# End of the rotary attention stage: three weight-turn groups stand ahead of the last spread, and the last chunk's first output tile takes its high-part products first

## The chip, the cores and the metric

The kernel runs on one core of one Trainium2 chip. The metric is the device time of one execution in microseconds, the median of three runs. Engines are named as in the profile: PE is TensorE (matmul), PEld its weight load, DVE is VectorE, ACT is ScalarE, POOL is GpSimd, SP is SyncE, which here only issues DMAs.

## The reference

Two layers of cross attention and feed-forward run over x of 2 x 2048 tokens by 512. The change touches the first attention and what is made ready in it for the first feed-forward block:

```python
q = layer_norm(query_sequences, ln_g, ln_b); k, v = ...            # 128 context keys per batch
qh, kh = rope(heads(q @ Wq)), rope(heads(k @ Wk))                   # 16 heads of 64
aw = GROK_SCALE * tanh(qh @ kh^T / 8 / GROK_SCALE)                  # then causal and pad mask
out = (softmax(aw) @ vh) @ Wo ;  x = x + out
...
xq = round(x_norm / scale), scale from max|x_norm| over all tokens  # first feed-forward
gate, up = xq @ whole(w_gate).T, xq @ whole(w_up).T                 # 1408 wide
h = fake_quant(silu(gate) * up) ;  x = x + h @ whole(w_down).T
```

The scale of `xq` needs the greatest absolute value over all tokens, so the feed-forward block can't begin before the last output tile of the attention has been added to x.

## The kernel before, in words

The rotary stage works on 16 chunks of 256 tokens (`NC` = 16), two tiles of 128 rows each. `chunks` lets every engine run `body(n, c, b, b_next)` for n = 0 to 16; body n handles the attention of chunk n and, under "O0" and "O1", the output product of chunk n - 1. Body 16 has only the two output tiles left. Each engine's order of work is what its `body` says, written out by hand; engines meet at counting semaphores (`wait_ge` and `then_inc`).

A chunk has four units of four heads (`UNITS` = 4, numbered p). For each, PE makes `scores`, ACT takes Tanh and Exp, PE makes `sums` (row sums in `sum_ps`) and `values` (`pv_ps`), and ACT copies the values to `attn`, counted by `raw_ready`. DVE turns the four row sums into reciprocals (L968 to L976, `recip_ready`). `spread(0)` and `spread(1)` (L1098) are small PE products that bring the reciprocals to the layout of `attn`, each into two banks of PSUM; DVE multiplies them in with `weigh(g)` (L926), which frees the bank. ACT rounds each weighed part to `attn_hi` (L761, `attn_hi_ready`) and POOL makes the rest `attn_lo` (L699, `attn_lo_ready`). `output(t)` multiplies one tile by Wo in eight blocks of three products, high by high, high by low, low by high (L1027 to L1029), and DVE adds it to x (`add_out`, L863 in the last body).

`Ahead` holds the whole-number weights of the feed-forward block. SP fetches them at the stage's end (L688, `ahead_rows`, counted by `ahead.loaded`). They have to be transposed: `ahead.turn` (L217) makes one of 12 groups by eight PE transposes (four in groups 5 and 11), ACT's `ahead.take` (L223) copies each from PSUM to `gateT` or `upT`. The six places of PSUM they use (`turn_places`) are the four banks of the scores, then `pv_ps` and `sum_ps`. Groups 0 to 5 (`GROUPS_AHEAD` = 6) stand at the start of body 16 on PE, ahead of `output(0)`; groups 6 to 11 stand behind `output(1)`. After the last tile DVE makes the greatest value over all tokens (L1004, L1006), PE turns it round with one small product (L1172), DVE makes the scales, and the feed-forward stage begins with ACT's `scale_rows` (L1246).

`pe.wait_ge(capped, UNITS * NC)` says that every Tanh has read its scores, so the score banks are free; `pe.wait_ge(raw_ready, UNITS * NC)` says the same of `pv_ps`.

Of the kernel before, what the change touches and what calls it, by code (L numbers as in the profile page):

```python
# [14 lines left out]
P = 128  # L15
# [22 lines left out]
UNITS = H0 // 4  # L38
BLOCKS = HD0 // P
# [229 lines left out]
def rope_attention_stage(nc, io, xres, front_offset, ident, seen, ahead):  # L269
# [7 lines left out]
    NT, NC, CPBA = ROPE_TILES, ROPE_CHUNKS, ROPE_CPB  # L277
    with ExitStack() as stage:
        def sb(name, shape, dt=F32):
            return stage.enter_context(nc.sbuf_tensor("a_" + name, shape, dt))  # L280
# [4 lines left out]
        def sem(name):  # L285
            return stage.enter_context(nc.semaphore("a_" + name))
# [14 lines left out]
        wo_hi, wo_lo = (sb("wo_" + x, [P, BLOCKS, D], F32R) for x in ("hi", "lo"))  # L301
# [19 lines left out]
        bank_full = sem("bank_full")  # L321
# [5 lines left out]
        attn_hi_ready, attn_lo_ready = sem("attn_hi_ready"), sem("attn_lo_ready")  # L327
        q_ready, score_full, capped, exped = sem("q_ready"), sem("score_full"), sem("capped"), sem("exped")
# [291 lines left out]
        attn_hi = nc.alloc_sbuf_tensor_at("a_attn_hi_parts", [P, 2, 2, 2, ROPE_CHUNK], F32R, offset=front_offset + 4 * TPC * ROW)  # L620
        attn_lo = sb("attn_lo_parts", [P, 2, 2, 2, ROPE_CHUNK], F32R)
# [2 lines left out]


        score_banks = score_ps[:].rearrange("p u h c -> p (u h c)").bitcast(BF16).rearrange("p (i c) -> p i c", i=4)
        turn_places = [score_banks[:, i, :] for i in range(4)] + [x[:].rearrange("p a c -> p (a c)").bitcast(BF16) for x in (pv_ps, sum_ps)]

        last_out = ring.use(NC, 0, plan(NC)["O0"])
# [6 lines left out]
        with nc.Block() as block:  # L636
# [383 lines left out]
            def _(pe):  # L1020
# [5 lines left out]
                def parts(out, hi, lo, w_hi, w_lo, first, last):  # L1026
                    nc.tensor.matmul(out, hi, w_hi, start=first, stop=False)  # L1027
                    nc.tensor.matmul(out, hi, w_lo, start=False, stop=False)  # L1028
                    return nc.tensor.matmul(out, lo, w_hi, start=False, stop=last)  # L1029

                def place(h):

                    return h % 2 * 2 + h // 2
# [14 lines left out]
                def probabilities(n, b, p):  # L1048
                    if isinstance(n, int) and n % CPBA == 0:
                        pe.wait_ge(masked, b * UNITS + p + 1)  # L1050
                    else:
                        pe.wait_ge(exped, n * UNITS + p + 1)

                def values(n, b, p):
                    probabilities(n, b, p)
                    if p >= 1 or not isinstance(n, int) or n >= 1:
                        pe.wait_ge(raw_ready, n * UNITS + p)
                    for h in range(4):
                        last = nc.tensor.matmul(pv_ps[h % 2 * DH0:(h % 2 + 1) * DH0, h // 2, :], vals[:, b, 4 * p + h, :],  # L1059
                                                probs[:, p % 2, place(h), :], start=True, stop=True)  # L1060
                    last.then_inc(pv_full, 1)
# [8 lines left out]
                def body(n, c, b, b_next):  # L1070
                    s = plan(n)

                    def begin(what):
                        u = ring.use(n, 0, s[what])
                        who, count = u.reuse
                        pe.wait_ge(freed[who], count)
                        return u.out

                    def sums(p):
                        probabilities(n, b, p)  # L1080
                        if p == 0 and (not isinstance(n, int) or n >= 1):
                            pe.wait_ge(recip_ready, n)
                        for h in range(4):
                            last = nc.tensor.matmul(sum_ps[32 * h:32 * (h + 1), 0, :], sum_to[:, UNITS - 1 - p:UNITS - 1 - p + 32], probs[:, p % 2, place(h), :],
                                                    start=(p == 0), stop=(p == UNITS - 1))
                        last.then_inc(summed, 1)

                    def spread(m):

                        if m == 0:  # L1090
                            pe.wait_ge(recip_ready, n + 1)
                            if isinstance(n, int) and n == 0:
                                pe.wait_ge(pick_ready, 1)
                        out = [begin(f"B{2 * m + i}") for i in range(2)]
                        for i in range(2):
                            for j in range(2):
                                heads = slice(H0 // UNITS * (2 * m + i) + 2 * j, H0 // UNITS * (2 * m + i) + 2 * j + 2)
                                last = nc.tensor.matmul(out[j][:, i, :], pick_heads[:, heads, :].rearrange("p h d -> p (h d)"), recip[:, 1, :], start=True, stop=True)  # L1098
                        last.then_inc(bank_full, 2)

                    def output(t):
                        if t == 0:
                            pe.wait_ge(attn_lo_ready, UNITS * n - 2)
                        out = begin(f"O{t}")
                        tokens = slice(t * P, (t + 1) * P)
                        for k in range(BLOCKS):
                            if t == 0 and k == BLOCKS // 2:
                                pe.wait_ge(attn_lo_ready, UNITS * n)
                            at = (slice(None), k // 4, k // 2 % 2, k % 2, tokens)
                            last = parts(out[:].rearrange("p a c -> p (a c)"), attn_hi[at], attn_lo[at], wo_hi[:, k, :], wo_lo[:, k, :],  # L1110
                                         k == 0, k == BLOCKS - 1)
                        last.then_inc(bank_full, 1)

                    first = isinstance(n, int) and n == 0
                    if "Q2" in s:
                        if not first:
                            project(begin("Q2"), 2)
                        project(begin("Q3"), 3)
                    if first:
                        sums(0)  # L1120
                        scores(n, b, 2)
                    if isinstance(n, int) and n == NC:
                        pe.wait_ge(ahead.loaded, 16)
                        pe.wait_ge(ahead.ident_ready, 1)
                        pe.wait_ge(capped, UNITS * NC)
                        pe.wait_ge(raw_ready, UNITS * NC)
                        for g in range(ahead.GROUPS_AHEAD):
                            ahead.turn(nc, g, turn_places[g])
                    if "O0" in s:
                        output(0)  # L1130
                    if "X0" in s:
                        pe.wait_ge(xn_ready, 1 + NT * (n + 2))
                        turn_x(begin("X0"), 0, xn)
                    if "Q2" in s and not first:
                        sums(0)
                        scores(n, b, 2)
                    if "X0" in s:
                        turn_x(begin("X1"), 1, xn)
                    if "Q2" in s:
                        sums(1)  # L1140
                        scores(n, b, 3)
                        values(n, b, 1)
                        sums(2)
                    if "O0" in s:
                        output(1)
                    if "Q2" in s:
                        sums(3)
                    if "X0" in s:
                        pe.wait_ge(x_lo_ready, 2 * (n + 2))
                        for g in range(2):  # L1150
                            project(begin(f"Q{g}"), g)
                    if "Q2" in s:
                        values(n, b, 2)
                    if "X0" in s:
                        scores(n + 1, b_next, 0)
                    if "Q2" in s:
                        spread(0)
                        values(n, b, 3)
                    if "X0" in s:
                        scores(n + 1, b_next, 1)  # L1160
                    if "Q2" in s:
                        spread(1)
                    if "X0" in s:
                        values(n + 1, b_next, 0)

                chunks(pe, body)
                for g in range(ahead.GROUPS_AHEAD, len(ahead.GROUPS)):
                    pe.wait_ge(ahead.taken, g - len(turn_places) + 1)
# [1590 lines left out]
```

## Time and profile before

| | us |
|---|---|
| median of three runs | 1538.83 |
| lowest, highest | 1538.43, 1538.96 |
| profiled execution, its own time | 1538.38 |
| profiled execution, span from first to last instruction | 1536.6 |
| outside the span | 1.8 |

The profiled execution agrees with the timed ones to 0.03%, so times read from its trace can be held against the median.

### The profile page before, as it was taken

What the parts mean: (1) busy time and instruction counts of PE and PEld (TensorE: products, weight loads), DVE (VectorE), ACT (ScalarE), POOL (GpSimd) and SP (SyncE); (2) the same over time, 40 slices, a digit from 0 to 9 for tenths busy, and PEclk for the clock granted to TensorE, in tenths of its full rate; (3) what the DMA queues carried; (4) which work ended last, traced back from release to release, by engine and by line L of the source; (5) the groups of instructions that cost most, each with busy time, mean ns of one, the idle gap of its engine ahead of it and who ended that gap; (6) DMA issues with size and microseconds to landing.
All of it is one profiled execution on the core that took longest, in us unless ns stands there. A gap on an engine that the chain in (4) does not pass through costs nothing. (4 is left out here: it accounts for less than half of the span.)

```text
span 1536.6 us, 30084 instructions
## 1 busy us (share of the span) xinstructions
PE 1455.9 (95%) x10634; PEld 1074.7 (70%) x10634; DVE 1199.3 (78%) x2402; ACT 882.1 (57%) x2094; POOL 499.8 (33%) x434
## 2 busy tenths in 40 slices
PE   7899999999999999899999989999999977998997
PEld 5677777777777776644443468888888856876885
DVE  5688888897888666688879968888888756787775
ACT  2444444444444443665558648888888865764442
POOL 0122222222222221200004745455554424664333
PEclk9999999999999999999999999999999988999998
DMA  8411111110111101133107510000000007225641
GB/s 305 164 46 44 44 44 44 45 41 14 36 35 44 35 8 76 45 151 151 76 1 293 220 40 3 3 2 3 4 3 4 3 1 274 84 99 187 192 154 60
DMA packets 47807, 118.34 MB, mean 77 GB/s; under 512 B 9422, under 2 KB 15950, under 8 KB 46032
## 3 DMA queue, kind: packets, MB, share of 16 engines
q1 hardware_dynamic: 42016, 100.03, 18.3%
q0 software_dynamic: 5680, 16.85, 2.8%
q8 instruction: 67, 1.10, 0.3%
q14 instruction: 44, 0.36, 0.1%
HBM read 78.90 MB, written 39.80 MB: 77 GB/s over the span
## 5 line engine op out<-in xcount | busy, mean ns | idle before, releaser
L1784 ACT ACTIVATE c_probs<-c_score,c_minus_top 128x128 f32<-128x128 f32 x512 | 183.5, 423 | 3.0 <-DVE c_minus_top L1896 3.0
L1739 POOL TENSOR_TENSOR c_probs<-c_probs,c_recip 128x1024 f32<-128x1024 f32 x64 | 121.6, 1900 | 171.1 <-DVE c_recip L1902 171.1
L699 POOL TENSOR_TENSOR a_attn_lo_parts<-a_attn,a_attn_hi_parts 128x512 fp32r<-128x512 f32 x64 | 80.6, 1292 | 250.4 <-ACT a_attn_hi_parts L761 250.4
L1784 ACT ACTIVATION_READ_ACCUMULATOR c_probs<-c_score,c_minus_top 128x1 f32 x512 | 134.9, 264 | 0.0
L757 ACT COPY a_attn<-a_pv_ps 128x512 f32<-128x512 f32 x64 | 36.9, 577 | 164.5 <-PE a_pv_ps L1059 164.5
L1446 POOL TENSOR_TENSOR xres<-xres,b_delta 128x512 f32<-128x512 f32 x24 | 48.3, 2028 | 209.2 <-DVE b_delta L1503 209.2
L430 PE MATMUL a_bank<-a_x_hi_parts,a_wq_hi 128*128 128x256 f32 x512 | 107.0, 291 | 0.3 <-PEq L445 0.3
L430 PE MATMUL a_bank<-a_x_lo_parts,a_wq_hi 128*128 128x256 f32 x512 | 103.2, 283 | 0.0
L1027 PE MATMUL a_bank<-a_wo_hi,a_attn_hi_parts 128*128 128x512 f32 x256 | 102.7, 401 | 0.0
L430 PE MATMUL a_bank<-a_x_hi_parts,a_wq_lo 128*128 128x256 f32 x512 | 102.7, 282 | 0.0
L2353 ACT CAST d_xT_hi<-d_turn 128x512 fp32r<-128x512 f32 x71 | 41.7, 587 | 106.0 <-PE d_turn L2590 106.0
L1029 PE MATMUL a_bank<-a_wo_hi,a_attn_lo_parts 128*128 128x512 f32 x256 | 101.2, 396 | 0.0
L1028 PE MATMUL a_bank<-a_wo_lo,a_attn_hi_parts 128*128 128x512 f32 x256 | 101.2, 395 | 0.0
L726 ACT ACTIVATE a_x_full<-a_bank,a_shift,a_gain 128x256 f32<-128x256 f32 x60 | 30.2, 554 | 116.9 <-PE a_bank L422 116.9
L1274 ACT ACTIVATE b_silu<-b_gate,ahead_scale 128x512 f32<-128x512 f32 x88 | 60.2, 684 | 56.1 <-PE b_gate L1368 55.5
L1368 PE MATMUL b_gate<-b_xT,ahead_gateT 128*128 128x512 bf16 x348 | 89.4, 379 | 2.8 <-ACT b_xT L1251 2.8
L695 POOL TENSOR_TENSOR a_x_lo_parts<-a_x_full,a_x_hi_parts 128x512 fp32r<-128x512 f32 x30 | 41.1, 1390 | 153.2 <-ACT a_x_hi_parts L732 153.2
L1368 PE MATMUL b_up<-b_xT,ahead_upT 128*128 128x512 bf16 x348 | 89.3, 379 | 0.0
L1309 DVE SCALAR_TENSOR_TENSOR b_hidden<-b_up,ahead_scale,b_silu 128x512 f32<-128x512 f32 x88 | 65.7, 747 | 30.0 <-PE b_up L1368 26.8
L430 PEld LDWEIGHTS a_bank<-a_x_hi_parts,a_wq_hi 128*128 128x128 f32 x512 | 78.8, 189 | 13.6 <-issue 7.9
L741 ACT ACTIVATE a_probs<-a_score_ps 128x1024 f32<-128x1024 f32 x64 | 65.8, 1028 | 37.7 <-PE a_score_ps L1044 37.7
L1893 DVE COPY_PREDICATED_SCALAR c_score<-c_masks,c_tiny 128x1024 f32 x64 | 82.2, 1284 | 6.2 <-issue 6.1
(322 smaller groups left out, 4317.5 us busy)
## 6 DMA issues: line engine op xcount, KB each, us to landing
hidden<-b_hidden SPq DMA_DIRECT2D x5, 2816.0 KB, 8.1
b_hidden<-hidden SPq DMA_DIRECT2D x5, 2816.0 KB, 11.6
xres<-in_x SPq DMA_DIRECT2D x8, 1024.0 KB, 14.2
d_we<-in_we SPq DMA_DIRECT2D x8, 1024.0 KB, 14.0
xres<-in_w_gate_up SPq DMA_DIRECT2D x7, 1024.0 KB, 5.4
d_got<-rows SPq DMA_DIRECT2D x20, 258.0 KB, 2.9
xres<-rows SPq DMA_DIRECT2D x19, 258.0 KB, 2.9
a_rot<-in_rot SPq DMA_DIRECT2D x16, 256.0 KB, 3.1
```

What stands on the lines that cost most here:

```text
L430: last = nc.tensor.matmul(out[:, i, :], w[:, k, cols], x[:, k, :], start=(j == 0 and i == 0), stop=(j == len(products) - 1 and i == 1))
L699: nc.gpsimd.tensor_tensor(of_spread(attn_lo, g), of_spread(attn, g), of_spread(attn_hi, g), ALU.subtract).then_inc(attn_lo_ready, 1)
L741: nc.scalar.activation(buf, score_ps[:, p % 2], ACT.Tanh, scale=1.0 / (DH0 ** 0.5 * GROK)).then_inc(capped, 1)
L1027: nc.tensor.matmul(out, hi, w_hi, start=first, stop=False)
L1028: nc.tensor.matmul(out, hi, w_lo, start=False, stop=False)
L1029: return nc.tensor.matmul(out, lo, w_hi, start=False, stop=last)
L1274: nc.scalar.activation(silu[:, u % RING, :], gate_ps[:, u % RING, :], ACT.Silu, scale=gate_scale[:, i:i + 1]).then_inc(silu_ready, 1)
L1309: nc.vector.scalar_tensor_tensor(hidden[:, n % KEPT, i, :], up_ps[:, u % RING, :], up_scale[:, i:i + 1], silu[:, u % RING, :], ALU.mult, A ...
L1368: last = nc.tensor.matmul(ps[:, u % RING, :], w[:, k, i * P:(i + 1) * P], xT[:, n % 2, k, :], start=(k == 0), stop=(k == KB - 1))
L1739: nc.gpsimd.tensor_tensor(part, part, recip[:, t % 2, heads].unsqueeze(2).to_broadcast([P, HALF, KEYS]), ALU.mult).then_inc(scaled, 1)
L1784: last = nc.scalar.activation(probs[:, t, at, :], score_ps[:, h, g, :], ACT.Exp, bias=minus_top[:, h, g:g + 1], accum_out=total[:, t, at:a ...
L1893: ch.step(nc.vector.copy_predicated(part, masks[:, j, t, :].unsqueeze(1).to_broadcast(shape), tiny[:].unsqueeze(2).to_broadcast(shape)))
```

## The change

Body 15 on PE (`n == NC - 1`) makes the groups 0 to 2 right behind `values(n, b, 2)`, with the waits for the weights, for the identity and for `capped`. Body 16 makes only groups 3 to 5, with the wait for `raw_ready` too. The first output tile of body 16 is made by a function of its own, `output_high_first`: the 16 products with `attn_hi` first, in their old order among themselves, and then the eight with `attn_lo`. It waits for `attn_hi` ahead of the first and the ninth product and for `attn_lo` ahead of the seventeenth and the twenty-first. The second tile and everything on the other engines stay as they were.

```diff
--- before.py
+++ after.py
@@ -624,6 +624,7 @@
 
 
         score_banks = score_ps[:].rearrange("p u h c -> p (u h c)").bitcast(BF16).rearrange("p (i c) -> p i c", i=4)
+        GROUPS_EARLY = 3
         turn_places = [score_banks[:, i, :] for i in range(4)] + [x[:].rearrange("p a c -> p (a c)").bitcast(BF16) for x in (pv_ps, sum_ps)]
 
         last_out = ring.use(NC, 0, plan(NC)["O0"])
@@ -1098,6 +1099,27 @@
                                 last = nc.tensor.matmul(out[j][:, i, :], pick_heads[:, heads, :].rearrange("p h d -> p (h d)"), recip[:, 1, :], start=True, stop=True)
                         last.then_inc(bank_full, 2)
 
+                    def output_high_first():
+                        out, tokens = begin("O0")[:].rearrange("p a c -> p (a c)"), slice(0, P)
+                        for k in range(BLOCKS):
+                            if k % (BLOCKS // 2) == 0:
+                                pe.wait_ge(attn_hi_ready, UNITS * (n - 1) + (2 if k == 0 else UNITS))
+                            high = attn_hi[:, k // 4, k // 2 % 2, k % 2, tokens]
+                            nc.tensor.matmul(out, high, wo_hi[:, k, :], start=(k == 0), stop=False)
+                            nc.tensor.matmul(out, high, wo_lo[:, k, :], start=False, stop=False)
+                        for k in range(BLOCKS):
+                            if k % (BLOCKS // 2) == 0:
+                                pe.wait_ge(attn_lo_ready, UNITS * (n - 1) + (2 if k == 0 else UNITS))
+                            last = nc.tensor.matmul(out, attn_lo[:, k // 4, k // 2 % 2, k % 2, tokens], wo_hi[:, k, :], start=False, stop=(k == BLOCKS - 1))
+                        last.then_inc(bank_full, 1)
+
+                    def weights_ahead(groups):
+                        pe.wait_ge(ahead.loaded, 16)
+                        pe.wait_ge(ahead.ident_ready, 1)
+                        pe.wait_ge(capped, UNITS * NC)
+                        for g in groups:
+                            ahead.turn(nc, g, turn_places[g])
+
                     def output(t):
                         if t == 0:
                             pe.wait_ge(attn_lo_ready, UNITS * n - 2)
@@ -1120,13 +1142,10 @@
                         sums(0)
                         scores(n, b, 2)
                     if isinstance(n, int) and n == NC:
-                        pe.wait_ge(ahead.loaded, 16)
-                        pe.wait_ge(ahead.ident_ready, 1)
-                        pe.wait_ge(capped, UNITS * NC)
                         pe.wait_ge(raw_ready, UNITS * NC)
-                        for g in range(ahead.GROUPS_AHEAD):
-                            ahead.turn(nc, g, turn_places[g])
-                    if "O0" in s:
+                        weights_ahead(range(GROUPS_EARLY, ahead.GROUPS_AHEAD))
+                        output_high_first()
+                    elif "O0" in s:
                         output(0)
                     if "X0" in s:
                         pe.wait_ge(xn_ready, 1 + NT * (n + 2))
@@ -1151,6 +1170,8 @@
                             project(begin(f"Q{g}"), g)
                     if "Q2" in s:
                         values(n, b, 2)
+                    if isinstance(n, int) and n == NC - 1:
+                        weights_ahead(range(GROUPS_EARLY))
                     if "X0" in s:
                         scores(n + 1, b_next, 0)
                     if "Q2" in s:
```

How PE's queue stands around the last spread before the change (`a_pv_ps` rows are `values(2)` and `values(3)`, rows with `a_pick_heads` are `spread(0)` and `spread(1)`, rows with `ahead_rows` are the turns of the weights):

```order
L1059 MATMUL a_pv_ps<-a_probs,a_vals 64x256 [waits a_raw_ready,a_exped]
L1059 MATMUL a_pv_ps<-a_probs,a_vals 64x256 x3
L1098 MATMUL a_bank<-a_recip,a_pick_heads 128x256 [waits a_freed_by_dve,a_recip_ready]
L1098 MATMUL a_bank<-a_recip,a_pick_heads 128x256 x3
L1059 MATMUL a_pv_ps<-a_probs,a_vals 64x256 [waits a_raw_ready,a_exped]
L1059 MATMUL a_pv_ps<-a_probs,a_vals 64x256 x3
L1098 MATMUL a_bank<-a_recip,a_pick_heads 128x256 [waits a_freed_by_dve]
L1098 MATMUL a_bank<-a_recip,a_pick_heads 128x256 x3
L217 MATMUL a_score_ps<-ahead_ident,ahead_rows 128x128 [waits a_capped,a_raw_ready,ident16_ready,ld_ahead]
L217 MATMUL a_score_ps<-ahead_ident,ahead_rows 128x128 x31
L217 MATMUL a_pv_ps<-ahead_ident,ahead_rows 128x128 x8
L217 MATMUL a_sum_ps<-ahead_ident,ahead_rows 128x128 x4
```

The same place in the changed kernel:

```order
L1060 MATMUL a_pv_ps<-a_probs,a_vals 64x256 [waits a_raw_ready,a_exped]
L1060 MATMUL a_pv_ps<-a_probs,a_vals 64x256 x3
L217 MATMUL a_score_ps<-ahead_ident,ahead_rows 128x128 [waits a_capped,ident16_ready,ld_ahead]
L217 MATMUL a_score_ps<-ahead_ident,ahead_rows 128x128 x23
L1099 MATMUL a_bank<-a_recip,a_pick_heads 128x256 [waits a_freed_by_dve,a_recip_ready]
L1099 MATMUL a_bank<-a_recip,a_pick_heads 128x256 x3
L1060 MATMUL a_pv_ps<-a_probs,a_vals 64x256 [waits a_raw_ready,a_exped]
L1060 MATMUL a_pv_ps<-a_probs,a_vals 64x256 x3
L1099 MATMUL a_bank<-a_recip,a_pick_heads 128x256 [waits a_freed_by_dve]
L1099 MATMUL a_bank<-a_recip,a_pick_heads 128x256 x3
L217 MATMUL a_score_ps<-ahead_ident,ahead_rows 128x128 [waits ident16_ready,a_capped,ld_ahead,a_raw_ready]
L217 MATMUL a_score_ps<-ahead_ident,ahead_rows 128x128 x7
```

24 of the 44 transposes have moved from behind `spread(1)` to between `values(2)` and `spread(0)`; their first one there waits for the weights, the identity and the score banks only.

How the first output tile begins before the change (its first six of 24 products):

```order
L1027 MATMUL a_bank<-a_wo_hi,a_attn_hi_parts 128x512 [waits a_freed_by_dve,a_attn_lo_ready]
L1028 MATMUL a_bank<-a_wo_lo,a_attn_hi_parts 128x512
L1029 MATMUL a_bank<-a_wo_hi,a_attn_lo_parts 128x512
L1027 MATMUL a_bank<-a_wo_hi,a_attn_hi_parts 128x512
L1028 MATMUL a_bank<-a_wo_lo,a_attn_hi_parts 128x512
L1029 MATMUL a_bank<-a_wo_hi,a_attn_lo_parts 128x512
```

And the last two high blocks and the low products of that tile in the changed kernel, with the first product of the second tile:

```order
L1108 MATMUL a_bank<-a_wo_hi,a_attn_hi_parts 128x512
L1109 MATMUL a_bank<-a_wo_lo,a_attn_hi_parts 128x512
L1108 MATMUL a_bank<-a_wo_hi,a_attn_hi_parts 128x512
L1109 MATMUL a_bank<-a_wo_lo,a_attn_hi_parts 128x512
L1113 MATMUL a_bank<-a_wo_hi,a_attn_lo_parts 128x512 [waits a_attn_lo_ready]
L1113 MATMUL a_bank<-a_wo_hi,a_attn_lo_parts 128x512 x3
L1113 MATMUL a_bank<-a_wo_hi,a_attn_lo_parts 128x512 [waits a_attn_lo_ready]
L1113 MATMUL a_bank<-a_wo_hi,a_attn_lo_parts 128x512 x3
L1028 MATMUL a_bank<-a_wo_hi,a_attn_hi_parts 128x512 [waits a_freed_by_dve]
```

In place of a low product at every third row, all low products now stand last, and the waits for `attn_lo` with them.

## Rows read from the trace of the kernel before

**Rows 1.** the page, busy time, share and instructions of each engine

```profile
PE 1455.9 (95%) x10634; PEld 1074.7 (70%) x10634; DVE 1199.3 (78%) x2402; ACT 882.1 (57%) x2094; POOL 499.8 (33%) x434
```

**Rows 2.** timeline of PE, 607 to 618 us: start, us, engine, line, operation, [idle before]

```profile
607.58 1.08 PE L1059 MATMUL a_pv_ps<-a_probs,a_vals 128*64 128x256 f32 x8
611.23 0.61 PE L1098 MATMUL a_bank<-a_recip,a_pick_heads 128*128 128x256 bf16 x4 [2.57 <-DVE a_recip L976]
611.77 1.13 PE L1059 MATMUL a_pv_ps<-a_probs,a_vals 128*64 128x256 f32 x8
613.31 1.01 PE L1098 MATMUL a_bank<-a_recip,a_pick_heads 128*128 128x256 bf16 x4 [0.41 <-DVE a_attn L926]
614.12 2.90 PE L217 MATMUL a_score_ps<-ahead_ident,ahead_rows 128*128 128x128 bf16 x32
...
617.49 0.48 PE L1027 MATMUL a_bank<-a_wo_hi,a_attn_hi_parts 128*128 128x512 f32 x1
```

**Rows 3.** timeline of PE, 623 to 637 us

```profile
623.18 0.39 PE L1027 MATMUL a_bank<-a_wo_hi,a_attn_hi_parts 128*128 128x512 f32 x1
...
628.78 1.96 PE L217 MATMUL a_score_ps<-ahead_ident,ahead_rows 128*128 128x128 bf16 x32
630.58 0.61 PE L217 MATMUL a_pv_ps<-ahead_ident,ahead_rows 128*128 128x128 bf16 x8
...
632.51 0.49 PE L1172 MATMUL a_bank<-ident,a_row_scale 128*128 128x128 f32 x2 [1.10 <-DVE a_row_scale L1006]
636.69 0.61 PE L1342 MATMUL b_bank<-ahead_ident,b_whole_x 128*128 128x128 bf16 x4 [3.70 <-DVE b_whole_x L1290]
```

**Rows 4.** timeline of DVE, 613 to 630 us

```profile
614.36 1.29 DVE L926 TENSOR_TENSOR a_attn<-a_bank,a_attn 128x512 f32<-128x512 f32 x2 [1.20 <-PE a_bank L1098]
...
620.38 0.17 DVE L936 RECIPROCAL ahead_sigm<-ahead_clip 128x2 f32<-128x2 f32 x1
623.38 0.69 DVE L863 CUSTOM_DVE_ANT_0 xres<-a_bank,xres 128x512 f32<-128x512 f32 x1 [2.83 <-PE a_bank L1029]
...
628.98 0.69 DVE L863 CUSTOM_DVE_ANT_0 xres<-a_bank,xres 128x512 f32<-128x512 f32 x1 [3.58 <-PE a_bank L1029]
```

**Rows 5.** timeline of ACT, 612 to 636 us

```profile
613.42 1.14 ACT L761 CAST a_attn_hi_parts<-a_attn 128x512 fp32r<-128x512 f32 x2
615.09 1.22 ACT L761 CAST a_attn_hi_parts<-a_attn 128x512 fp32r<-128x512 f32 x2 [0.53 <-DVE a_attn L926]
...
629.44 3.76 ACT L223 COPY ahead_upT<-a_score_ps 128x1024 bf16<-128x1024 bf16 x4 [6.47 <-PE a_score_ps L217]
...
634.90 1.52 ACT L1246 ACTIVATE b_scaled<-xres,ahead_shift,ahead_rstd 128x512 f32<-128x512 f32 x2 [0.29 <-PEq L636]
```

**Rows 6.** stretches, end of the rotary stage: busy us per engine, granted clock, DMA

```profile
613.00:616.00 3.00, 2.69 (x22) 2.47 (x23) 1.80 (x4) 2.47 (x5) 1.88 (x2) 0.50 0.00 0
617.00:628.00 11.00, 11.00 (x58) 9.01 (x56) 5.32 (x41) 5.93 (x8) 7.22 (x3) 1.00 0.01 1
629.00:632.00 3.00, 2.41 (x44) 2.23 (x40) 2.76 (x10) 2.56 (x3) 0.70 (x1) 1.00 0.00 0
633.00:636.00 3.00, 0.00 (x0) 0.00 (x0) 1.51 (x7) 2.71 (x5) 0.00 (x0) 1.00 0.01 3
637.00:639.00 2.00, 1.81 (x17) 1.37 (x16) 1.58 (x4) 2.00 (x4) 0.00 (x0) 0.50 0.69 206
```

**Rows 7.** DMA issues, 590 to 612 us: size, us to landing

```profile
ahead_rows<-whole_rows SPq DMA_DIRECT2D x1, 2816.0 KB, 9.2
```

**Rows 8.** timeline of SP's DMA queue, 590 to 612 us

```profile
590.88 0.32 SPq L688 DMA_DIRECT2D ahead_rows<-whole_rows  x1
```

**Rows 9.** timeline of POOL, 605 to 640 us

```profile
614.12 5.00 POOL L699 TENSOR_TENSOR a_attn_lo_parts<-a_attn,a_attn_hi_parts 128x512 fp32r<-128x512 f32 x4 [24.99 <-ACT a_attn_hi_parts L761]
...
630.97 0.70 POOL L718 TENSOR_TENSOR ahead_rstd<-ahead_rstd,a_minus_half 128x2 f32<-128x2 f32 x1 [5.94 <-DVE ahead_rstd L164]
```

**Rows 10.** a later stretch, columns as in group 6

```profile
892.60:895.90 3.30, 2.88 (x7) 2.35 (x8) 1.83 (x6) 2.15 (x3) 1.12 (x2) 0.50 0.78 303
```

## The prediction, made before the changed kernel was run

> **What bounds the kernel now.** I read the page first: TensorE (PE) is busy 95% of the span [rows 1], so what counts is where PE stands still or does work in the way of others. The change lies in one place, so I then read the timeline of PE there [rows 2, 3]. Three things are to be seen. After the third `values` of chunk 15 (607.58 + 1.08 = 608.66 us) PE idles 2.57 us until DVE's reciprocal chain lets `spread(0)` start at 611.23. Behind `spread(1)` it makes the 44 weight turns from 614.12 on, and its first output matmul starts only at 617.49. Both output tiles then run without a gap (24 matmuls from 617.49 to 623.18, 24 to 628.78) and the last turns follow. The DVE timeline shows who waits: DVE is done with everything else at 620.55 (620.38 + 0.17) and then idles 2.83 us for the first output tile, later 3.58 us for the second [rows 4]. ACT has its next copy only when the second set of turns comes, at 629.44, and its copies plus DVE's scale chain end just before 634.90, the first step of the feed-forward stage [rows 5]. So from 614 to 629 PE's queue sets the end: what it saves there moves everything behind it. The table of stretches adds the clock: granted 0.50 (1.2 GHz) between 613 and 616, right after the 2.57 us of idling, 1.00 (2.4 GHz) from 617 to 628 and again with the turns at 629 to 632, and 0.50 after the 3.70 us of idling ahead of 636.69 [rows 3, 6].
>
> **The early turns.** Three groups of eight transposes now stand between `values(2)` and `spread(0)`. In a stretch at clock 1.00, 32 of them took 628.78 to 630.58, 56 ns each [rows 3], so 24 take 1.35 us. From 608.7 they end near 610.1, tail included 610.3. They are hidden by DVE's reciprocal chain, which holds `spread(0)` to 611.23 anyway: cost 0, with 0.9 us to spare. Without that cover they would cost 1.35 us. Their waits: the weight rows were sent for at 590.88 and landed 9.2 us later, at 600.1 [rows 7, 8], 8.6 us ahead; the Tanh of the last scores, which frees their PSUM banks, belongs to the scores whose probabilities the `values(2)` and the sums ahead of it have already used or read, so it is past. If a wait were late, the queue behind it on PE would be `spread(0)`, `values(3)`, `spread(1)`, and through them DVE's weighing, ACT's rounding and POOL's subtraction.
>
> **The clock in the last spread.** With the gap filled, PE idles about 1.1 us there in place of 2.57 us. The nearest row is the 1.10 us of idling after the turns and ahead of the peak matmul at 632.51, after which 633 to 636 still shows 1.00 [rows 3, 6]; the fall came only after the 3.70 us that followed. So I take it that the clock stays at 1.00 through 613 to 616. `spread(1)` still starts at 613.31, since it waits for DVE [rows 2]. It held PE 0.81 us (to 614.12) at half clock; `spread(0)` at full clock held it 0.54 us (611.23 to 611.77, the row of `values(3)` being the next on PE), so the turns start at 613.85.
>
> **The late turns.** 20 remain: 1.13 us at 56 ns, to 614.98. At half clock (twice 56) they take 2.24 us from 614.12, to 616.36.
>
> **The first output tile.** Its first matmul needs the bank that DVE frees by weighing part 2 (614.36 + 0.65 = 615.0 before; with `spread(1)` shorter by 0.3 to 0.4 us some 614.7) and the high parts 0 and 1, ready at 613.42 + 1.14 = 614.56 [rows 4, 5]. So it starts at 614.98, 2.51 us before its old 617.49; in the half-clock case at 616.36, 1.13 us before. A matmul takes 5.69 / 24 = 0.237 us of queue in this tile, 0.233 in the next [rows 2, 3]. High products of the second half start 8 matmuls in, at 616.9, and need ACT's last rounding, done at 616.31. Low products start 16 in, at 618.8, and those of the second half 20 in, at 619.7. POOL makes the four low parts back to back from 614.12 in 5.00 us, so two are there at 616.62 and all at 619.12 [rows 9]: 0.6 us ahead of need. In the old order the first low product is the third matmul, which would wait to 616.62; the new order is thus worth about 1.6 of the 2.51 us. The number of products is the same (48 in the two tiles), so the order itself costs nothing; two waits more stand in PE's queue within the tile, met by then.
>
> **What follows.** The first tile ends 2.51 us earlier, at about 620.9 for DVE, which is free from 620.55 (0.3 us of slack). The second tile, the six later turn groups, ACT's copies, DVE's scale chain and the feed-forward stage move with it: 628.78 becomes 626.27, 634.90 becomes 632.39. ACT idles 6.47 us ahead of its copy at 629.44 [rows 5] and POOL 5.94 us ahead of its small power at 630.97 [rows 9], so neither stands against 2.51 us. Sum against the profiled execution: 1538.38 - 2.51 = 1535.9 us. That execution lies 0.45 us under the median of the three runs, 1538.83, so on the median the forecast is **1536.3 us**. 0.2% is 3.1 us, about what a measurement of this kernel can tell from no change; the forecast lies within that.
>
> **Unknown ends.** The feed-forward stage begins at half clock (637 to 639 at 0.50, PE busy 1.81 of 2 us [rows 6]). How this stretch lies against work that comes 2.51 us earlier, no row shows. I bound it by the longest that I see dense at half clock there: 892.6 to 895.9, 3.30 us with PE busy 2.88 at 0.50 [rows 10], which at full clock would be 1.44 us of work. One such stretch more, or one fewer, is 1.4 us either way, at this place or later, wherever PE rests long enough for the clock to fall. I take 0, the old order of events kept, and both ends for the range.
>
> **Rivals.**
>
> *The turns don't hold the clock* (1 in 10). Then 613 to 616 runs at 0.50 as before and the gain is 1.13 us: **1537.7**. Against it: PE did little but turns from 614.12 to 616.85 and the clock rose to 1.00 within them (0.50 up to 616, 1.00 from 617), and at 629 to 632, nearly all turns, it stayed at 1.00 [rows 2, 6]. The Trainium skill speaks for this rival: "TensorE: Matmul & The Clock Gate", Part 4 on the PE-mode transpose, says that a transpose does not count as PE-busy in the same way and does not bring the full clock. By that rule the sum would be 1537.7, by the rows 1536.3; this trace disagrees with the rule, so it gets a small chance only.
>
> *A later half-clock stretch drops out* (27 in 100). Work that comes earlier may meet a pause of PE such that the clock does not fall there: 2.51 + 1.4 = 3.9, **1534.9**. For it: the stretch at 892.6 is not idle time, PE works through it. Against it: its place is set by the pause ahead of it, which the change does not touch.
>
> *One is added, and most of the gain goes back* (18 in 100). 2.51 - 1.4 = 1.1, **1537.7**, up to 1538.5 if the new stretch is dense throughout (3.30 / 2 = 1.65) and the first tile is also late by some of POOL's 0.6 us.
>
> *The other side: the early turns hold up the last spread* (4 in 100). They stand in PE's in-order queue ahead of `spread(0)`; if the 2816 KB of weight rows land late, all behind waits as long. It costs nothing up to a landing at about 609.8 (611.23 less 1.35 and the tail), 18.9 us after the issue; beyond that it is one to one. Slower by 0.2% needs 2.5 + 3.1 = 5.6 us more, a landing 24.5 us after issue: **1542**. Against it: 9.2 us in this trace [rows 7], and it is the only transfer that SP issues between 590 and 612 [rows 8].
>
> **How the numbers follow.** The forecast has 41 in 100, with its own range 1535.5 to 1537.2; of these, 9 lie beyond 0.2%. Faster by over 0.2% is then 27 + 9 = 36; slower 4; within 0.2% the remaining 60. The range for 8 in 10 runs from the dropped stretch with some more (1533.6) to the added one (1538.6).
>
> **What would show it.** In the changed kernel: 24 turns between 608.7 and 610.3; `spread(0)` still near 611.2; granted clock 1.00 at 613 to 616; the first output matmul near 615.0 and no gap ahead of its low products; DVE's wait for the first tile shrunk from 2.83 to about 0.3 us; the first step of the feed-forward stage near 632.4. I am wrong if the clock still falls at 613, if low products wait for POOL, or if stretches after 640 at half clock come or go.

## The result and the profile after

| | median us | runs | ratio to before, 95% |
|---|---|---|---|
| before | 1538.79 | 15 | |
| changed | 1535.24 (1533.91 to 1537.44) | 15 | 0.9979 (0.9971 to 0.9987) |
| changed, measured once more | 1535.10 (1533.91 to 1537.58) | 11 | 0.9975 (0.9966 to 0.9984) |

The changed kernel is faster by 0.21% (0.13 to 0.29), some 3.2 us; its median lies 3.55 us under that of before. The profiled execution took 1535.24 us, its span 1533.4 us.

PE's share of the span is as before [rows 1]:

```profile
PE 1453.3 (95%) x10610; PEld 1073.0 (70%) x10634; DVE 1199.6 (78%) x2402; ACT 881.9 (58%) x2094; POOL 499.8 (33%) x434
```

PE's timeline around the last spread and the two output tiles (start, us, engine, line, operation, what ended the idling ahead), to be held against [rows 2, 3]; lines are those of the changed kernel:

```profile
606.60 1.08 PE L1060 MATMUL a_pv_ps<-a_probs,a_vals 128*64 128x256 f32 x8
607.61 1.51 PE L217 MATMUL a_score_ps<-ahead_ident,ahead_rows 128*128 128x128 bf16 x24
610.24 0.61 PE L1099 MATMUL a_bank<-a_recip,a_pick_heads 128*128 128x256 bf16 x4 [1.12 <-DVE a_recip L977]
...
612.33 0.60 PE L1099 MATMUL a_bank<-a_recip,a_pick_heads 128*128 128x256 bf16 x4 [0.46 <-DVE a_attn L927]
612.76 0.61 PE L217 MATMUL a_score_ps<-ahead_ident,ahead_rows 128*128 128x128 bf16 x8
...
613.85 0.48 PE L1108 MATMUL a_bank<-a_wo_hi,a_attn_hi_parts 128*128 128x512 f32 x1
...
617.43 0.39 PE L1109 MATMUL a_bank<-a_wo_lo,a_attn_hi_parts 128*128 128x512 f32 x1
617.66 2.03 PE L1113 MATMUL a_bank<-a_wo_hi,a_attn_lo_parts 128*128 128x512 f32 x8
619.53 0.40 PE L1028 MATMUL a_bank<-a_wo_hi,a_attn_hi_parts 128*128 128x512 f32 x1
...
625.13 1.96 PE L217 MATMUL a_score_ps<-ahead_ident,ahead_rows 128*128 128x128 bf16 x32
...
628.86 0.49 PE L1193 MATMUL a_bank<-ident,a_row_scale 128*128 128x128 f32 x2 [1.10 <-DVE a_row_scale L1007]
633.04 0.61 PE L1363 MATMUL b_bank<-ahead_ident,b_whole_x 128*128 128x128 bf16 x4 [3.69 <-DVE b_whole_x L1311]
```

All of it comes 0.98 us earlier than in the profile of before already at the first row (606.60 against 607.58): that execution of before ran 3.4 us at half clock near 70 us, this one didn't (over the twelve profiles below this row starts at 606.6 to 607.0 us without such a stretch, at 607.3 to 608.0 with 3.4 us of it). So I count from the start of this row, the third `values` of chunk 15. `spread(0)` comes at 3.64 us (3.65 before), `spread(1)` at 5.73 (5.73). The 24 early turns fill the gap, of which 1.12 us are left in place of 2.57. The first output matmul comes at 7.25 us in place of 9.91; the last high product at 617.43 is followed by the first low one at 617.66, the usual step. The second set of turns, behind the two output tiles, begins at 18.53 in place of 21.20.

DVE, ACT and POOL there, against [rows 4, 5, 9]:

```profile
612.96 1.29 DVE L927 TENSOR_TENSOR a_attn<-a_bank,a_attn 128x512 f32<-128x512 f32 x2 [0.78 <-PE a_bank L1099]
...
618.97 0.17 DVE L937 RECIPROCAL ahead_sigm<-ahead_clip 128x2 f32<-128x2 f32 x1
619.73 0.69 DVE L864 CUSTOM_DVE_ANT_0 xres<-a_bank,xres 128x512 f32<-128x512 f32 x1 [0.59 <-PE a_bank L1113]
...
625.32 0.69 DVE L864 CUSTOM_DVE_ANT_0 xres<-a_bank,xres 128x512 f32<-128x512 f32 x1 [3.58 <-PE a_bank L1030]
```

```profile
612.40 2.51 ACT L762 CAST a_attn_hi_parts<-a_attn 128x512 fp32r<-128x512 f32 x4
...
625.79 3.76 ACT L223 COPY ahead_upT<-a_score_ps 128x1024 bf16<-128x1024 bf16 x4 [4.23 <-PE a_score_ps L217]
...
631.25 1.52 ACT L1267 ACTIVATE b_scaled<-xres,ahead_shift,ahead_rstd 128x512 f32<-128x512 f32 x2 [0.29 <-PEq L637]
```

```profile
613.10 5.05 POOL L700 TENSOR_TENSOR a_attn_lo_parts<-a_attn,a_attn_hi_parts 128x512 fp32r<-128x512 f32 x4 [24.95 <-ACT a_attn_hi_parts L762]
```

DVE waits 0.59 us for the first tile, not 2.83. ACT rounds all four parts in one go (before it had 0.53 us of idling between them). POOL's four low parts end at 618.15, some 0.45 us ahead of the low products of the second half at some 618.6. The first scaling step of the feed-forward stage stands at 631.25, that is 24.65 us from the start of `values`; before it was 27.32 (634.90 - 607.58). I call this the local length; it fell by 2.67 us.

The clock there (stretches: busy us per engine with instructions, granted clock, DMA), against [rows 6]:

```profile
613.00:616.00 3.00, 3.00 (x28) 2.63 (x26) 3.00 (x5) 2.85 (x7) 2.90 (x3) 1.00 0.00 0
617.00:628.00 11.00, 10.76 (x80) 8.82 (x78) 6.55 (x38) 6.75 (x9) 6.93 (x3) 1.00 0.00 1
630.00:633.00 3.00, 0.00 (x0) 0.00 (x0) 1.57 (x7) 2.47 (x4) 0.00 (x0) 0.60 0.21 38
633.00:636.00 3.00, 2.77 (x24) 2.33 (x25) 2.45 (x6) 2.62 (x5) 0.00 (x0) 0.50 1.04 256
```

It stays at 1.00 behind the gap. But it falls at the feed-forward stage's start as before, here for 6.8 us in place of 3.4.

### The profile page after: what moved, and what is told of

The parts are those of the page before. It is cut to its first block and busy times, and to the rows that moved or that the text cites. A ratio compares the mean times of both kernels' runs of the same rounds, so it can differ in the third digit from the quotient of the medians.

```text
span 1533.4 us, 30061 instructions
## 1 busy us (share of the span) xinstructions
PE 1453.3 (95%) x10610; PEld 1073.0 (70%) x10634; DVE 1199.6 (78%) x2402; ACT 881.9 (58%) x2094; POOL 499.8 (33%) x434
## 5 line engine op out<-in xcount | busy, mean ns | idle before, releaser
L1028 PE MATMUL a_bank<-a_wo_hi,a_attn_hi_parts 128*128 128x512 f32 x248 | 99.5, 401 | 0.0
L1030 PE MATMUL a_bank<-a_wo_hi,a_attn_lo_parts 128*128 128x512 f32 x248 | 98.1, 395 | 0.0
L1029 PE MATMUL a_bank<-a_wo_lo,a_attn_hi_parts 128*128 128x512 f32 x248 | 98.0, 395 | 0.0
```

## The experiments

The whole time has a scatter of some 2 us, of the size of what is sought, so I read each theory first from the profile by two lengths: the local length above, and the start of the feed-forward stage, from its first scaling step to its first 512-wide gate matmul. In the table, the fall of the clock and the first output matmul count from the start of the third `values` too, and all but the last column are us of one profiled execution. The ratios are to the kernel before as measured beside each run.

| kernel | clock behind the gap | first output matmul | local length | start of feed-forward | median us, ratio |
|---|---|---|---|---|---|
| before | falls at 5.1 us | 9.91 | 27.32 | 6.68 | |
| before again | falls at 3.5 us | 10.39 | 27.82 | 7.19 | 1539.42, 1.0000 (0.9990 to 1.0010) |
| order alone | falls at 3.7 us | 9.66 | 27.06 | 7.60 | 1537.82, 0.9998 (0.9989 to 1.0006) |
| gap filled alone | held | 9.07 | 26.50 | 7.78 | 1535.99, 0.9991 (0.9982 to 1.0000) |
| early turns, old order | held | 9.06 | 26.48 | 7.20 | 1537.45, 1.0001 (0.9989 to 1.0013) |
| gap filled, new order | held | 8.60 | 25.99 | 7.20 | 1539.72, one run |
| changed | held | 7.25 | 24.65 | 7.20 | 1535.24, 0.9979 |
| changed again | held | 7.26 | 24.65 | 7.74 | 1535.10, 0.9975 |
| four groups early | held | 7.12 | 24.53 | 7.78 | 1536.09, 0.9983 (0.9974 to 0.9992) |
| changed, warm start | held | 7.25 | 24.65 | 6.50 | 1534.48, 0.9969 (0.9958 to 0.9980) |
| before, warm start | falls at 3.7 us | 10.39 | 27.81 | 6.49 | 1536.50, 0.9988 (0.9978 to 0.9998) |
| four early, warm start | held | 7.11 | 24.53 | 6.50 | 1534.49, 0.9969 (0.9958 to 0.9980) |

**Early turns alone**, the first tile in its old order:

```diff
                         weights_ahead(range(GROUPS_EARLY, ahead.GROUPS_AHEAD))
-                        output_high_first()
-                    elif "O0" in s:
+                    if "O0" in s:
                         output(0)
```

> The early turns alone, the first output tile in its old order. I read a local length, from the start of the third values of chunk 15 to the first scaling step of the feed-forward stage: 27.32 us before (607.58 to 634.90), 24.65 us in the changed kernel (606.60 to 631.25). My theory: the third product of the tile waits for POOL's first two low parts, 9.04 us after the start (616.62 in the trace of before), so the first output matmul comes near 9.05 us in place of 9.91 and the local length is 26.5 us, the whole time 0.85 us under before. Rival, the order of the products adds nothing: 24.65 us, 2.7 us under before.

The local length is 26.48 us. PE's and POOL's timelines show the cause:

```profile
614.91 0.39 PE L217 MATMUL a_sum_ps<-ahead_ident,ahead_rows 128*128 128x128 bf16 x4
616.92 0.50 PE L1028 MATMUL a_bank<-a_wo_hi,a_attn_hi_parts 128*128 128x512 f32 x1 [1.62 <-POOL a_attn_lo_parts L700]
```

```profile
614.36 4.99 POOL L700 TENSOR_TENSOR a_attn_lo_parts<-a_attn,a_attn_hi_parts 128x512 fp32r<-128x512 f32 x4 [24.93 <-ACT a_attn_hi_parts L762]
```

PE ends its last turn of this set at 615.30 and then idles 1.62 us for POOL's second low part (614.36 plus half of 4.99 us). In the old order the wait for the first two low parts stands ahead of the tile's first product, not of the third, which is the first to use one. So the new function moves two things, the low products and that wait. Moving the wait alone would let just two products go earlier, some 0.5 us by my estimate from 0.237 us each; no run tried it. The turns moved away buy nothing on their own beyond what the clock gives (26.48 us here, 26.50 with the gap merely filled, below). The whole time (1.0001, down to 0.9989) can't tell 0.85 us from nothing.

**Order alone**, all turns left where they were:

```diff
-                        weights_ahead(range(GROUPS_EARLY, ahead.GROUPS_AHEAD))
+                        weights_ahead(range(ahead.GROUPS_AHEAD))
                         output_high_first()
...
-                    if isinstance(n, int) and n == NC - 1:
-                        weights_ahead(range(GROUPS_EARLY))
```

> The new order of the first output tile alone, all six groups of turns behind the last spread as before. My theory: the low parts were there before the old first output matmul (616.62 against 617.49), so the order alone gives nothing where the clock falls in the last spread: local length 27.3 us, no change of time. Should the clock not fall there in this execution, the 44 turns end 8.73 us after the start and the length is 26.1 us. Rival, the order is what made the gain: 25.7 us or less with the clock at half, 1.6 us under before.

```profile
610.63 0.97 PE L1099 MATMUL a_bank<-a_recip,a_pick_heads 128*128 128x256 bf16 x4 [2.56 <-DVE a_recip L977]
...
614.21 1.95 PE L217 MATMUL a_score_ps<-ahead_ident,ahead_rows 128*128 128x128 bf16 x32
...
616.64 0.48 PE L1108 MATMUL a_bank<-a_wo_hi,a_attn_hi_parts 128*128 128x512 f32 x1
```

```profile
610.00:613.00 3.00, 2.37 (x12) 1.19 (x12) 1.83 (x4) 0.00 (x0) 0.00 (x0) 0.62 0.00 0
```

The length, 27.06 us, lies between the two expected. The clock fell, but earlier than in the first profile, at 610.7; so the local length depends on where it falls, which none of the theories had. Held against the two executions of before with a fall as early (3.5 and 3.7 us behind the start, 27.82 and 27.81 us long), the order alone gives some 0.75 us: in those PE waits 0.41 and 0.40 us for POOL's low parts ahead of the first output matmul, and here it doesn't. My theory that it gives nothing was worked out for a fall at 5.1 us, which did not come here. The whole time (0.9998, down to 0.9989) can't tell 0.75 us from nothing.

**Gap filled alone**, 24 transposes more and no work moved:

```diff
                     if "Q2" in s:
                         values(n, b, 2)
+                    if isinstance(n, int) and n == NC - 1:
+                        pe.wait_ge(ahead.loaded, 16)
...
+                        for g in range(3):
...
+                                    nc.tensor.transpose(turn_places[g][:, at], ahead.rows[:, w * IT + r + j, k * P:(k + 1) * P], ahead.ident[:])
```

> The kernel before, with groups 0 to 2 turned twice: 24 transposes more that fill the gap ahead of the last spread and write what the later ones write again; no work leaves the end and the order of products is the old one. My theory: the clock stays at 1.00 in the six microseconds behind the gap, the 44 late turns end 8.73 us after the start, then POOL's first two low parts hold the tile to 9.05 us: local length 26.5 us, 0.85 us under before. Rival, transposes do not hold the clock: granted clock 0.50 there, local length 27.3 us, time as before.

```profile
610.59 0.61 PE L1098 MATMUL a_bank<-a_recip,a_pick_heads 128*128 128x256 bf16 x4 [1.12 <-DVE a_recip L976]
...
612.67 0.60 PE L1098 MATMUL a_bank<-a_recip,a_pick_heads 128*128 128x256 bf16 x4 [0.46 <-DVE a_attn L926]
...
616.01 0.50 PE L1027 MATMUL a_bank<-a_wo_hi,a_attn_hi_parts 128*128 128x512 f32 x1 [0.29 <-POOL a_attn_lo_parts L699]
```

```profile
610.00:613.00 3.00, 1.96 (x16) 1.12 (x17) 1.78 (x4) 0.74 (x2) 0.00 (x0) 1.00 0.00 0
613.00:616.00 3.00, 2.72 (x47) 2.54 (x44) 2.70 (x5) 2.85 (x6) 2.56 (x3) 1.00 0.00 0
```

The granted clock stays at 1.00 and the local length is 26.50 us as expected, though PE does more work. At 616.01 it is POOL that PE waits for. So the transposes held the clock here; over the twelve profiles it held in all eight with turns in this gap and fell in all four without. Holding it is worth 0.82 us of local length against the first profile of before and 1.32 against the second. The Trainium skill, "TensorE: Matmul & The Clock Gate", Part 4, says of PE-mode transposes that they don't count as PE-busy in the same way; these runs do not bear that out, and the warm start below shows it again.

**Gap filled and new order**, the case that completes the four with the clock held; its edit is that of the last two together, so all 44 turns still stand ahead of the tile:

> The gap filled with 24 transposes whose results are made again later, all 44 turns left behind the last spread, the new order of products. It completes the four cases with the clock held: old order with late turns 26.50 us, old order with early turns 26.48, new order with early turns 24.65. My theory: the 44 turns end 8.7 us after the start and the tile starts there, local length 26.1 to 26.2 us, so the order needs the early turns. Rival, the order alone makes the 1.8 us once the clock is held: 24.7 us.

```profile
615.78 1.95 PE L217 MATMUL a_score_ps<-ahead_ident,ahead_rows 128*128 128x128 bf16 x32
...
618.22 0.47 PE L1108 MATMUL a_bank<-a_wo_hi,a_attn_hi_parts 128*128 128x512 f32 x1
```

The local length is 25.99 us, 0.1 us less than expected. The order gives 0.51 us (26.50 to 25.99) as long as 44 turns stand ahead of it, and the early turns give 0.02 (26.50 to 26.48) as long as the order is the old one. Both together give 1.85 (26.50 to 24.65), so the 2.67 us of the change are 0.82 from the clock and 1.85 from these two. They hang on each other: without the order PE waits for POOL, without the early turns it is still turning.

**Four groups early**:

```diff
-        GROUPS_EARLY = 3
+        GROUPS_EARLY = 4
```

> Four groups early in place of three (32 transposes, 1.8 us, still inside the 2.57 us of idling). My theory: DVE's weighing of part 2 and ACT's rounding, done about 7.1 us after the start, are the next gate of the first output matmul, which comes 7.25 us after it in the changed kernel; local length 24.45 to 24.65 us, time the same as the changed kernel to 0.2 us. Rival, PE's queue is still the only gate: 0.45 us less, 24.2 us.

```profile
611.67 0.61 PE L1099 MATMUL a_bank<-a_recip,a_pick_heads 128*128 128x256 bf16 x4 [0.68 <-DVE a_recip L977]
...
614.63 0.39 PE L217 MATMUL a_sum_ps<-ahead_ident,ahead_rows 128*128 128x128 bf16 x4
615.13 0.50 PE L1108 MATMUL a_bank<-a_wo_hi,a_attn_hi_parts 128*128 128x512 f32 x1
```

```profile
613.82 2.51 ACT L762 CAST a_attn_hi_parts<-a_attn 128x512 fp32r<-128x512 f32 x4
```

0.12 us of the 0.45 come through. PE's turns are over (the last of four starts at some 614.8) before the first output matmul at 615.13; ACT's second rounding (613.82 plus half of 2.51 us, 615.07) and DVE's weighing are the gate. Three groups were nearly enough. The median, 1536.09 us, can't tell 0.12 us from nothing.

**Before again and changed again**, without an edit:

> The kernel before once more, unchanged, for a second profile. My theory: where PE's clock falls differs from one execution to the next; the local length (start of the third values of chunk 15 to the first scaling step of the feed-forward stage) is 27.3 us where the clock falls in the last spread and some 26.5 us where it does not (the length with the gap filled and no work moved). The time differs from the kernel before by under 0.1%. Rival: the falls belong to the program, so they come at the same places as in the first profile (70, 613, 637, 893, 1244, 1394, 1418 us) and the length is 27.32 us.

```profile
610.33 1.04 PE L1098 MATMUL a_bank<-a_recip,a_pick_heads 128*128 128x256 bf16 x4 [2.57 <-DVE a_recip L976]
...
613.21 0.80 PE L1098 MATMUL a_bank<-a_recip,a_pick_heads 128*128 128x256 bf16 x4
...
617.07 0.50 PE L1027 MATMUL a_bank<-a_wo_hi,a_attn_hi_parts 128*128 128x512 f32 x1 [0.41 <-POOL a_attn_lo_parts L699]
```

```profile
610.00:613.00 3.00, 2.67 (x12) 1.21 (x12) 1.56 (x3) 0.00 (x0) 0.00 (x0) 0.54 0.00 0
```

> The changed kernel once more, unchanged. My theory: the local length is 24.6 to 24.7 us again, wherever the clock falls elsewhere, and the time is 2 to 3.5 us under before. Rival: the 3.5 us of the first measurement are all the change's own, so the time is 3.5 us under before to 0.5 us.

In the second execution of before the clock falls at 610.2, under `spread(0)`, which then takes 1.04 us in place of 0.61. The local length is 27.82 us, half a microsecond more than in the first. In the changed kernel it is 24.65 both times. So the change is worth 2.67 us against the one execution and 3.17 against the other; in all four profiles with an empty gap (twice before, the order alone, before with the warm start) the clock fell there. I had expected executions without a fall as well; none was seen. The median of the changed kernel lies 3.56 us under that of before measured beside it; this fits the rival, by which all 3.5 us are the change's own, as well as it fits the theory's upper end. The Trainium skill, "TensorE: Matmul & The Clock Gate", Part 1, says that the number of matmuls that run at the slow clock when a kernel starts varies from run to run. In the two profiles of before it is the place of a fall in mid-kernel that varies, 5.1 and 3.5 us behind the same row.

**Warm start**, 54 transposes of the identity that nobody reads, in the changed kernel and in the one before:

```diff
                 nc.tensor.matmul(peak_bank[:, 0, 0:P], ...).then_inc(ahead.peak_turned, 1)
+                spare = [x for x in bank if x is not peak_bank][0][:].rearrange("p a c -> p (a c)").bitcast(BF16)
+                for _ in range(24):
+                    nc.tensor.transpose(spare[:, 0:P], ahead.ident[:], ahead.ident[:])
...
+                    for _ in range(30):
+                        nc.tensor.transpose(bank[:, 1, 0:P], ahead.ident[:], ahead.ident[:])
                     turn_first(0)
```

> The changed kernel with 54 transposes of the identity that nobody reads: 24 behind the peak matmul and 30 at the start of the feed-forward stage, where PE stands idle for 3.69 us. My theory: in the changed kernel the clock is at half for 6.8 us there and the first 512-wide gate matmul comes 7.20 us behind the first scaling step (6.68 us before); with the clock kept at 1.00 it comes 6.0 to 6.5 us behind, and the time is some 1 us under the changed kernel. Rival, ACT's and DVE's work on the first tiles sets that start: 6.7 to 7.2 us, time as the changed kernel.

```profile
632.00:635.00 3.00, 2.17 (x34) 1.92 (x34) 1.62 (x4) 2.45 (x5) 0.00 (x0) 1.00 0.42 83
635.00:638.00 3.00, 2.50 (x36) 2.02 (x36) 1.71 (x4) 2.55 (x6) 0.00 (x0) 1.00 0.87 309
```

```profile
632.44 1.52 ACT L1270 ACTIVATE b_scaled<-xres,ahead_shift,ahead_rstd 128x512 f32<-128x512 f32 x2 [0.29 <-PEq L637]
```

```profile
638.94 0.81 PE L1394 MATMUL b_gate<-b_xT,ahead_gateT 128*128 128x512 bf16 x3
```

> The same 54 transposes in the kernel before. My theory: the start of the feed-forward stage shrinks from 6.68 us to 6.0 to 6.5 us, so the time is 0.3 to 1 us under before, and the local length stays 26.5 to 27.3 us. Rival, ACT and DVE set it: 6.7 us, time as before.

The clock stays at 1.00 and the stage's start takes 6.50 us (638.94 - 632.44) and 6.49, where it took 6.68 to 7.78 in the other profiles. A fall of 3.4 us there cost 0.2 us (6.68), one of 6.8 us 0.7 to 1.3 us. Part of the rival holds too: at full clock 6.5 us are left, in which PE still waits for DVE (0.40 us) and for ACT (0.34 and 0.23 us). The medians lie 0.6 us under the changed kernel measured beside it and 2.2 us under before. The first of these is too small for its intervals; the second is more than the 0.2 to 0.7 us that the start gives and than the 0.3 to 1 us expected, and its interval (0.02 to 0.22%) reaches down to 0.3 us.

**Four early with the warm start**, both edits together:

> Four groups early and the 54 unread transposes at the start of the feed-forward stage together. My theory: the two add up in the trace, local length 24.5 us and 6.5 us from the first scaling step to the first 512-wide gate matmul, and the time is 4 to 5 us under before, the lowest of all. Rival: what is saved there goes back at later falls of the clock, so the time is that of the changed kernel, 3.3 us under before.

The lengths add up (24.53 and 6.50 us), and the median is 1534.49 us, 0.9969 of before. It has the shortest profile (span 1531.7 us), but the interval overlaps that of the changed kernel; that it is faster than the changed kernel isn't shown, so the rival stands.

## Why the prediction was right, and where it was not

- **The gap.** 24 turns in 1.51 us, `spread(0)` where it was to 0.01 us: cost nothing, as forecast.
- **The clock in the last spread.** Held at 1.00. This was the forecast's choice against the rival by which turns don't hold it, and the filled gap showed that the filling does it, not the moved work.
- **Late turns and first output matmul.** Forecast 7.40 us from the start of `values`, measured 7.25: `spread(1)` held PE 0.43 us (612.33 to 612.76), not 0.54, and the 20 turns took 1.09 us, not 1.13.
- **The new order.** Forecast worth about 1.6 of the gain, measured 1.83 (26.48 to 24.65). The size came out, but the forecast put the wait of the old order at its third product, and it stands at the first. POOL's low parts were in time. DVE's slack was 0.59 us, not 0.3, since it too came earlier.
- **Local sum.** Forecast 2.51 us, measured 2.67 against the profile on which it was made.
- **Two terms were mis-sized.** The forecast took the local length of one execution for that of all; a second had 27.82 us, so the term is up to 3.17 us. And it set the change at the start of the feed-forward stage to 0, where the half clock lasted 6.8 us in place of 3.4 and 0.5 us was lost (7.20 against 6.68; the second execution of before had 7.19). On the means of two profiles each these are some 0.4 us more and 0.5 us less than forecast, and that they nearly cancel is luck.
- **Its last sign of being wrong.** Stretches at half clock behind 640 us did come and go: the one at 1244 us in the first profile of before is not in the first of after, which has one at 917 instead. But the second execution of before has one at 921 too and none near 1394 and 1418, where the first has two, so this happens without the change. The rival's premise that the pause ahead of such a stretch sets its place is not borne out: the same program has them at different places.
- **The total.** 1536.3 was forecast, 1535.24 measured, inside the range but 0.3 us under the forecast's own part of it; 3.55 us is 0.23%, so the greater weight on "within 0.2%" was off by a little, though the interval (0.13 to 0.29%) holds both.

From the start of `values` to the end of the span the profiles give 929.0 and 929.4 us before, 926.8 and 924.9 after: 2.2 to 4.5 us less. Up to the peak in the middle of the feed-forward block it was 199.1 and 199.9 before, 196.7 and 197.3 after, so 2.5 us on the mean. What the total has beyond that, some 0.8 us, comes behind that peak, where the change has edited nothing, and these profiles don't show that it is the change's own: from the peak to the end took 729.9 and 729.5 us before and 728.0 in before with the warm start, 730.1 and 727.6 after and 728.9 in after with the warm start. Over the twelve profiles this length goes with the time at half clock in it, from 727.0 us with 35 us of it (gap filled alone) to 730.2 with 46 (gap filled, new order). No run held the clock there, so that it is the cause isn't shown.

## What to carry to other kernels

An engine's gap ahead of a wait can take work from behind the wait for nothing, but look at what the work then uncovers: here it was POOL's result, and only asking for that result last turned the freed time into a gain (1.85 us for both moves, 0.02 for the early turns without the order). Filling a gap of PE can also pay through the clock; a kernel with such gaps should be compared by a local length in its trace, as its whole time scatters with the places where the clock falls.

## What was not expected of the hardware

- The same program has its stretches at half clock at different places in each execution: in two profiles of before the one in the last spread began at 612.7 and at 610.2 us, 5.1 and 3.5 us after the same row. The local length follows (27.32 and 27.82 us), and the whole time of one kernel runs from 1536.2 to 1541.8 us.
- At the start of the feed-forward stage PE idled 3.7 us in every profile without the warm start, and the stretch at half clock was 3.4 us long in one and 6.8 us in the others.
- 54 bf16 transposes that nobody reads kept the clock at 1.00 through that start.
